# A fourth sum for the experts' outputs, two sums loaded during the last turn, and a final addition on TensorE

**Profiler page.** One profiled execution on the slowest core, in us unless ns is written; L12 is line 12 of the kernel. 1 busy time (PEld: TensorE's weight loads), 2 busy tenths in 40 slices (PEclk: granted clock), 3 DMA queues, 4 the chain that ended last, 5 costly groups with the idle time before them and its releaser, 6 DMA issues. The chain is left out here.

```text
span 2089.2 us, 32778 instructions
## 1 busy us (share of the span) xinstructions
PE 1847.1 (88%) x10400; PEld 1035.1 (50%) x10400; DVE 1280.0 (61%) x2794; ACT 982.6 (47%) x2353; POOL 466.5 (22%) x432
## 2 busy tenths in 40 slices
PE   6889999999999999999999999999999998756650
PEld 2245534564455545654565345634564455445640
DVE  4556675767666666765666656675667666323336
ACT  1447454754466254735473547454753466112213
POOL 1130033002400051005100420033001400255575
PEclk8789999999999899999999999999998999879885
DMA  5149312210202030203020212012210201259968
GB/s 157 46 153 260 91 54 80 46 37 31 93 32 62 1 112 32 57 16 112 22 67 16 80 54 56 26 58 76 51 32 20 93 16 46 92 197 262 243 101 324
DMA packets 74743, 177.87 MB, mean 85 GB/s; under 512 B 15073, under 2 KB 32737, under 8 KB 73921
## 3 DMA queue, kind: packets, MB, share of 16 engines
q1 hardware_dynamic: 48560, 105.82, 16.3%
q0 software_dynamic: 26000, 69.78, 12.0%
HBM read 86.52 MB, written 88.64 MB: 84 GB/s over the span
## 5 line engine op out<-in xcount | busy, mean ns | idle before, releaser
L1380 DVE TENSOR_REDUCE negmax<-S 128x1 f32<-128x512 f32 x512 | 323.1, 683 | 160.6 <-PE S L919 160.3
L1190 ACT ACTIVATE pT<-S 128x512 f32<-128x512 f32 x512 | 272.3, 602 | 174.0 <-PE S L933 172.2
L793 POOL DMA_INDIRECT slots<-x2s,rows x256 | 249.7, 975 | 318.5 <-DVE rows L1348 242.9
L1145 ACT ACTIVATE probs<-S,negmax 128x128 f32<-128x128 f32 (+3 forms) x512 | 266.3, 529 | 89.0 <-DVE negmax L1260 61.9
L1260 DVE TENSOR_REDUCE negmax<-S 128x2 f32<-128x256 f32 (+3 forms) x256 | 208.6, 820 | 76.9 <-PE S L1010 74.5
L770 POOL TENSOR_SCALAR varps<-mv 128x4 f32<-128x4 f32 x16 | 3.6, 228 | 1013.9 <-DVE mv L1282 1013.9
L1020 PE MATMUL T<-ident,probs 128*128 128x128 f32 x1280 | 192.6, 282 | 14.3 <-DVE probs L1269 11.5
L1020 PEld LDWEIGHTS T<-ident,probs 128*128 128x128 f32 x1280 | 144.4, 142 | 104.0 <-issue 50.7
L531 ACT COPY pT<-T 128x512 f32<-128x512 f32 (+2 forms) x192 | 153.8, 801 | 79.6 <-PE T L1020 78.3
L1269 DVE TENSOR_SCALAR probs<-probs,rrow 128x128 f32<-128x128 f32 (+3 forms) x512 | 178.5, 391 | 9.1
L1010 PE MATMUL S<-k2s,parts 64*128 64x128 f32 (+3 forms) x1536 | 178.6, 342 | 0.0
(11 more groups left out here) (183 smaller groups left out, 2668.8 us busy)
## 6 DMA issues: line engine op xcount, KB each, us to landing
cross_w<-in_expert_w_dram SPq DMA_DIRECT2D x16, 768.0 KB, 6.6
pT<-in_expert_w_dram SPq DMA_DIRECT2D x16, 768.0 KB, 6.8
slots<-zero POOLq DMA_DIRECT2D x8, 1284.0 KB, 44.9
q_parts<-q1parts SPq DMA_DIRECT2D x32, 256.0 KB, 2.4
sum<-zero POOLq DMA_DIRECT2D x8, 1024.0 KB, 15.0
v2s<-slots SPq DMA_DIRECT2D x12, 642.0 KB, 6.0
k1st<-k_parts SPq DMA_DIRECT2D x48, 128.0 KB, 4.2
q1st<-q_parts SPq DMA_DIRECT2D x96, 64.0 KB, 4.3
```

What stands on the lines that cost most here:

```text
L793: pool.indirect_dma_start(out=slots, out_offset=bass.IndirectOffsetOnAxis(ap=rows[:, t * TOPK + j:t * TOPK + j + 1], axis=0), in_=x2s[:, t ...
L1145: nc.scalar.activation(probs[:, n % 3, j, 0:w], s_slot(at, "S2", n)[:, j, 0:w], ACT.Exp, bias=negmax[:, n % 4, j:j + 1], accum_out=rowsum[ ...
L1190: nc.scalar.activation(p1[:, i // 2, 2 * (i % 2) + j, :], s_slot(at, "X", n)[:, j, :], ACT.Exp).then_inc(s_sem(at, "X", n, j), 1)
L1380: nc.vector.tensor_reduce(negmax1[:, g % 2, j, i % 2, i // 2:i // 2 + 1], s_slot(at, "M", n)[:, j, :], AX_X, ALU.max, negate=True).then_in ...
```

**Timings so far.**

| what | value |
|---|---|
| time, median of 3 runs | 2086.06 us (2085.53 to 2089.2) |
| profiled execution: its own time, its span | 2091.13 us, 2089.2 us |
| PE, DVE, ACT, POOL busy, share of the span | 88%, 61%, 47%, 22% |
| granted TensorE clock, mean | 0.935 |
| first, last of the 64 adds issued by POOL | 1867.66, 2034.70 |
| DMA share, 1850 to 1900, 1900 to 1950, 1950 to 1990 | 0.84, 0.87, 0.90 |
| POOL's waits for landed adds, 1860 to 2040 | 6.9 + 1.5 us |
| first load of a sum issued, first final addition on DVE begun | 2038.48, 2045.82 |
| in 2050 to 2089: PE busy, granted clock, DMA share | 0.00 us, 0.50, 0.80 |
| matmul of a 128x512 tile in float32, L876 (xT by supw) | 636 ns |

**Reference program.**

```python
w, idx = jax.lax.top_k(probs, TOP_K)            # 8 of 64 experts for each token
w = w / jnp.sum(w, axis=-1, keepdims=True)
...
buf = zeros((E, CAPACITY + 1, H)).at[e_flat, slot].set(x[tok])   # 128 slots an expert
gu_e = einsum('ech,ehf->ecf', buf, expert_gate_up_w)
act = silu(gu_e[..., :I]) * gu_e[..., I:]
out_e = einsum('eci,eih->ech', act, expert_down_w)
y = out_e[e_flat, slot] * w_flat[:, None]       # zero for tokens beyond the capacity
y = y.reshape(T, TOP_K, H).sum(axis=1)
x = layernorm(x + y + shared)
```

**Change tried.** A fourth sum is added, and experts take the four in turn. In the last turn the first eight experts take all four and the last eight only the first two. SP waits for the first eight adds of that turn and loads the third and fourth sum, for all batches, while the last eight adds go on; it loads the other two when these have landed. VectorE adds the fourth sum to the third as they arrive. TensorE adds this to the second sum by two products with the identity that accumulate in PSUM, and VectorE adds the first sum to the result in PSUM. POOL adds nothing any more; its last turn of adds is written out behind a loop over the turns before. The fourth sum takes 4 MB of zeros more at the start.

```diff
--- before.py
+++ after.py
@@ -33,7 +33,7 @@
 LAST_ROW = 200000
 EPS = 1e-5
 MASKED = -1e30
-YS = 3
+YS = 4
 EU = 16
 XU = 16
 XG = 4
@@ -41,8 +41,11 @@
 PU = 4
 YU = 8
 
-SUM_OF = [s % YS for s in range(EU - 1)] + [1]
+SUM_OF = [s % YS for s in range(EU)]
+SUM_OF_LAST = [s % YS for s in range(8)] + [s % 2 for s in range(EU - 8)]
 ADDED_LAST = [max(u for u in (*range(s), *range(s - EU, 0)) if SUM_OF[u] == SUM_OF[s]) for s in range(EU)]
+ADDED_IN_LAST = [max(u for u in (*range(s), *range(-EU, 0)) if (SUM_OF_LAST if u >= 0 else SUM_OF)[u] == SUM_OF_LAST[s])
+                 for s in range(EU)]
 TURNS = E // EU
 
 
@@ -361,6 +364,9 @@
                  k2s[:, 0, :, :], k2s[:, 1, :, :], parts[:, 0, :, :], parts[:, 1, :, :])]
         fin2 = [home[:, i:i + 2, :].rearrange("p a (b n) -> p (a b) n", b=2)
                 for home in (v2s[:, :, :].rearrange("p a (c n) -> p (a c) n", c=2), zT) for i in range(0, UNITS, 2)]
+        pair_sums = [T[:, :, :], G[:, :, :], S[:, 0, :, :], S[:, 1, :, :]]
+        freed = cross_w[:, :, :, :].rearrange("p a c n -> p (a c) n").rearrange("p a (t n) -> p a t n", t=NT)
+        fin3 = [freed[:, i, :, :] for i in range(B - 2)] + [x1s[:, :, :], x2s[:, :, 0:D]]
         mvf = sb("mvf", [P, B, NT, 2])
         statf = sb("statf", [P, 2, NT, 6])
         varf = sb("varf", [P, B, NT])
@@ -438,9 +444,12 @@
         e_yo = sem("e_yo")
         y_add = [sem(f"y_add{i}") for i in range(EU)]
         f_in = [sem(f"f_in{i}") for i in range(B)]
+        f_one = [sem(f"f_one{i}") for i in range(B)]
+        f_two = [sem(f"f_two{i}") for i in range(B)]
+        f_three = [sem(f"f_three{i}") for i in range(B)]
+        f_early = sem("f_early")
         f_sum = sem("f_sum")
-        f_later = sem("f_later")
-        f_later0 = sem("f_later0")
+        f_pair = sem("f_pair")
         f_stat = sem("f_stat")
         f_moments = sem("f_moments")
         f_var = sem("f_var")
@@ -695,13 +704,22 @@
                         tokens_of_next(r, s)
             for s in range(XG - 1, EU - XU, XG):
                 tokens_of_next(TURNS - 1, s)
+            def load_sum(dst, i, b, landed):
+                sp.dma_start(dst[b], sums[i][b * SEQ:(b + 1) * SEQ, :].rearrange("(p t) n -> p t n", p=P)).then_inc(landed[b], 16)
+
+            for s in range(8):
+                sp.wait_ge(y_add[s], 16 * TURNS)
+            for s in range(8, EU):
+                sp.wait_ge(y_add[s], 16 * (TURNS - 1))
+            sp.wait_ge(e_down, (TURNS - 1) * EU + 8)
+            for b in range(B):
+                load_sum(fin1, 2, b, f_two)
+                load_sum(fin3, 3, b, f_three)
             for s in range(EU):
                 sp.wait_ge(y_add[s], 16 * TURNS)
-
             for b in range(B):
-                rows = slice(b * SEQ, (b + 1) * SEQ)
-                for dst, src in ((fin, sums[0]), (fin1, sums[1]), (fin2, sums[2])):
-                    sp.dma_start(dst[b], src[rows, :].rearrange("(p t) n -> p t n", p=P)).then_inc(f_in[b], 16)
+                load_sum(fin2, 1, b, f_one)
+                load_sum(fin, 0, b, f_in)
             for b in range(B):
                 sp.wait_ge(f_norm, NT * (b + 1))
                 sp.dma_start(out[b].rearrange("(p t) d -> p t d", p=P), fin[b]).then_inc(f_out, 16)
@@ -818,37 +836,33 @@
             for kind, n in last_stage("tensor"):
                 part(LAST, kind, n)
 
-            def add(r, first_turn=False):
+            def add(r, first_turn=False, last_turn=False):
+                sum_of = SUM_OF_LAST if last_turn else SUM_OF
+                added = ADDED_IN_LAST if last_turn else ADDED_LAST
                 for s in range(EU):
 
                     pool.wait_ge(e_yo, r * EU + s + 1)
 
-                    last = ADDED_LAST[s]
+                    last = added[s]
                     if last >= 0:
                         pool.wait_ge(y_add[last], 16 * (r + 1))
                     elif not first_turn:
                         pool.wait_ge(y_add[last], 16 * r)
                     alone(pool)
-                    pool.indirect_dma_start(out=sums[SUM_OF[s]], out_offset=bass.IndirectOffsetOnAxis(ap=idx_add[:, s:s + 1], axis=0),
+                    pool.indirect_dma_start(out=sums[sum_of[s]], out_offset=bass.IndirectOffsetOnAxis(ap=idx_add[:, s:s + 1], axis=0),
                                             in_=yos[s % YU], in_offset=None, compute_op=ALU.add).then_inc(y_add[s], 16)
 
             add(0, first_turn=True)
-            with pool.Fori(1, TURNS) as r:
+            with pool.Fori(1, TURNS - 1) as r:
                 add(r)
-            def later_sums(b):
-                pool.wait_ge(f_in[b], 16 * YS)
-                nc.gpsimd.tensor_tensor(fin2[b], fin1[b], fin2[b], ALU.add).then_inc(f_later, 1)
+            add(TURNS - 1, last_turn=True)
 
             def inverse(b):
                 pool.wait_ge(f_var, b + 1)
                 nc.gpsimd.tensor_tensor(rstdf[:, b, :], varf[:, b, :], minus_half[:], ALU.pow).then_inc(f_rstd, 1)
 
-            for b in range(1, 3):
-                later_sums(b)
             for b in range(B):
                 inverse(b)
-                if b + 3 < B:
-                    later_sums(b + 3)
 
         @block.tensor
         def _(pe):
@@ -1125,6 +1139,16 @@
             up(TURNS, -1)
             down(TURNS, -1, False)
 
+            for b in range(B):
+                pe.wait_ge(f_early, b + 1)
+                pe.wait_ge(f_one[b], 16)
+                if b >= len(pair_sums):
+                    pe.wait_ge(f_sum, b - len(pair_sums) + 1)
+                for half in range(2):
+                    i = product(pair_sums[b % len(pair_sums)][:, half, :].rearrange("p (t n) -> p t n", t=2), [ident[:], ident[:]],
+                                [home[b][:, 2 * half:2 * half + 2, :] for home in (fin3, fin2)])
+                i.then_inc(f_pair, 1)
+
         @block.scalar
         def _(a):
             def evac(at, use, n, dst, bias=None):
@@ -1504,13 +1528,14 @@
                                                op0=ALU.mult, op1=ALU.mult).then_inc(f_shift, 1)
 
             for b in range(B):
-                if b == 0:
-                    v.wait_ge(f_in[0], 16 * YS)
-                    nc.vector.tensor_tensor(fin2[0], fin1[0], fin2[0], ALU.add).then_inc(f_later0, 1)
-                    v.wait_ge(f_later0, 1)
-                else:
-                    v.wait_ge(f_later, b)
-                nc.vector.tensor_tensor(fin[b], fin[b], fin2[b], ALU.add).then_inc(f_sum, 1)
+                v.wait_ge(f_two[b], 16)
+                v.wait_ge(f_three[b], 16)
+                nc.vector.tensor_tensor(fin3[b], fin1[b], fin3[b], ALU.add).then_inc(f_early, 1)
+            for b in range(B):
+                v.wait_ge(f_in[b], 16)
+                v.wait_ge(f_pair, b + 1)
+                nc.vector.tensor_tensor(fin[b], pair_sums[b % len(pair_sums)].rearrange("p h (t n) -> p (h t) n", t=2), fin[b],
+                                        ALU.add).then_inc(f_sum, 1)
                 v.wait_ge(f_sum, b + 1)
                 for t in range(NT):
                     nc.vector.bn_stats(statf[:, b % 2, t, :], fin[b][:, t, :]).then_inc(f_stat, 1)
```

**Outcome.** Run time went down by 0.98%.

The changed kernel takes 2065.22 us (median of 4 runs, 2062.28 to 2067.45) against 2087.63 us for the kernel before, a ratio of 0.9902 with a 95% interval of 0.9872 to 0.9931. It is faster by about 22 us. The prediction of 2085 us was off by 20 us, and its range of 2075 to 2097 us did not hold the time.

The account below looks back on a forecast made before the run. It took the span behind attention as a chain of DMA adds, then a loop of final additions and norms. Last turn +6.5, tail -5.6 and fourth sum -2 gave -1.1 us, so 2085 us, range 2075 to 2097.

Parts of the forecast that it names:

- I give it 2 us: Earlier turns: a fourth sum relaxes the order of adds, saving 2 us, as POOL waited on sums only 8 us.
- near full: Earlier turns: the DMA engines have little room left, so relaxing the order of adds gains only 2 us.
- The last turn: Last eight adds alternate between two sums beside 8 MB of loads; at 5.5 us a landing, the last lands 6.5 us later.
- four landings after the turn's ninth add: Last turn: the last add lands at 2022.87 plus four landings, 2044.9 at 5.5 us each.
- nothing would be lost without loads beside the adds: Last turn: with a landing of 3.7 us and no loads alongside, alternating between two sums costs nothing.
- The tail: Final additions and norms over eight batches: 8.4 us saved by a faster pace, 2.8 us given back, net gain 5.6 us.
- A pace of 3.5 us a batch: Tail: without POOL's additions and with a third less to load, steps fall from 4.7 to 3.5 us, saving 8.4 us.
- The 2.8 us: Tail: loss ahead of the first batch, where TensorE's products replace a 1.23 us addition.
- four products at 2.6 us: Tail: TensorE's four 128x512 products take 2.6 us at the table's rate, about twice that at half clock.
- The strongest rival: Last turn: landings of 8.9 us put the last add 20 us late, about 2099 us; slower by over 0.2% had chance 0.33.

**Why the prediction was wrong.**

**The main cause.** The kernel became 22 us faster because the fourth sum shortened the first three turns of experts by 29 us, from 137.6 to 108.5 us. Adds to one sum have to wait for each other's landing, which takes about 7 us there, and with three sums that chain set the pace of the whole stage. The rest of the change cost 5.5 us of that: the last turn became 12.2 us longer and the tail 6.7 shorter. The fourth sum alone, zeroed and added to but never loaded, brought the kernel from 2084.16 to 2055.84 us and the first three turns to 108.8. The same four sums with exactly the old waits took 2083.75 us, against 2080.28 for the kernel before in the same batch, and the interval of the ratio (0.9982 to 1.0048) holds 1: it is the waits and not where the adds go. The Trainium skill, "DMA: Bandwidth & Descriptors", section "Rules for kernel authors", says why such waits have to be there: an accumulating DMA reads its destination and writes it later, so another write that lands in between is lost, and one has to wait for the earlier DMA's semaphore. No run here left a wait out, so that is not shown here.

**The step that failed: "I give it 2 us".** The prediction gave the fourth sum 2 us in the turns ahead of the last, and it was worth 29. It sized it by POOL's idle time that the trace puts down to landed adds, 8 us, and by DMA engines "near full" at a share of 0.84 to 0.90. Both readings were wrong.
- POOL sat idle for 62 us in those turns, 48.7 of them put down to VectorE's outputs. VectorE was itself waiting for landed adds, through its 8 buffers, and where both engines needed the same landing the trace named for POOL the engine that finished last, as one wait read closely shows. The sign was there before the change was made. At 1939.45 us VectorE wrote one half of the buffers, `x1T`, and at 1939.98 POOL began to add from the other, `xT`: VectorE was five experts ahead and could not be what POOL waited for. The add that both needed had landed at 1939.2. VectorE's own waits for landed adds, 63.5 us in those turns where POOL had 5.4, were the other sign.
- A DMA share of 0.9 was no ceiling. With the waits relaxed the same work moved at 304 GB/s instead of 240, and the share read 1.04.

The gain has two parts. With four sums but each add waiting for the third before it, the kernel took 2073.58 us: 10 us less than with the old waits, and the three turns fell from 134.6 to 124.3. That is what it had cost that 16 experts don't divide by three, which put two adds of each turn right behind the add two before them on the same sum. Waiting for the fourth add back instead of the third gave the other 18 us. That figure is across two batches; by their ratios it is 23, by the stage in the traces 15.5.

**The last turn: right mechanism, wrong size.** The prediction had the last eight adds, alternating between two sums beside 8 MB of loads, end at four landings after the turn's ninth add, and put a landing at 5.5 us, 6.5 us in all. The chain of four is right, but it starts at the tenth add: 2022.87 us, which the prediction names for the ninth, is the tenth add's time, and the ninth was issued at 2021.00. The size of the term was off: the median landing took 7.1 us and the turn lost 12.2 us. The sum also left out the 0.8 us from a landing to the next issue. That 1987.45 + 4 x 7.1 is 2015.9, and the last add landed at 2016.0, is partly chance: the three steps from issue to issue took 7.9, 8.0 and 8.6 us, and the last landing only 4.0. With the loads put off until all adds had landed, landings were back at 3.8 us and the turn at 34.8 us instead of 45.3, so the loads are what stretched it. That nothing would be lost without loads beside the adds was nearly so: 34.8 us against 33.1 in the kernel before. The Trainium skill, "DMA: Bandwidth & Descriptors", section "Queues, rings and completion order", says that each DMA engine goes round-robin, packet by packet, between the queues it has work for; 7.1 us beside loads and 3.8 us without agree with that.

**The tail: about right, in part by luck.** Net 5.6 us were expected and 6.7 us measured. A pace of 3.5 us a batch was forecast and 3.43 came, against an average of 4.7, which saves 8.9 us over seven steps. For TensorE's late start 2.8 us were put down, and the first final addition came 9.66 us after the last landing instead of 7.43, so 2.2 us later. Three things in this want a closer look:
- What POOL's addition had cost shows in VectorE's own rows. Before, from the fourth final addition on, VectorE worked without a gap from one to the next; its small addition of epsilon to the variance took 1.33 us while POOL added and 0.17 us once POOL had no more to add, and that is the whole difference between steps of 4.4 and 3.3 us. The first three steps were longer still (4.9, 4.9 and 6.7 us). With POOL in TensorE's place the tail took 46.8 us, 4.0 less than before, so only 2.7 of the 6.7 us are TensorE's, by one execution each.
- The 2.8 us do not follow from the terms given for them: products of 2.6 us, or twice that, in place of an addition of 1.23 us give 1.4 or about 4 us. The first batch's products took 6.00 us, 4.8 more than the addition. That only 2.2 us came of it is because the load that the first batch waited for was the first to be issued and not the third, and landed 3.4 us after the last add instead of 6.2. The prediction had no such term, and that its 2.8 us came out near is luck.
- The prediction priced four products at 2.6 us at the full clock, but each shows as two matmul rows, and a batch took 3.45 us once the clock was up and 6.00 us for the first batch, after a stretch whose mean granted clock was 0.57. That is just VectorE's pace of 3.43 us; a little more work on TensorE would have set the pace of the tail.

**What the rest of the change was worth.** Last turn and tail together went from 83.9 to 89.4 us: closing two of the sums early, loading them early and the identity products did not quite pay for loading a fourth sum. Without early loads the changed kernel took 2066.84 us, with POOL in TensorE's place 2067.14, and with all of it 2065.22: none of the three can be told from another by the intervals of their ratios. The kernel with the fourth sum zeroed and added to but never loaded took 2055.84 us; it leaves out 4 MB of loads and an addition that the result needs, so it is no version to compare with.

**The strongest rival**, landings of 8.9 us in the last turn and 2099 us, did not come: with 7.1 us the last turn did lose nearly twice what was forecast, but the fourth sum's 29 us covered it.

**What to carry to other kernels.**

When operations that must not overlap are dealt to n targets in turn, their pace can be a landing divided by n, and that division is to be checked against the measured pace before any list of waits is believed: 7 us and 0.8 us over three targets is 2.6 us, near the 2.9 us that each add took (2.6 once two waits a turn for a nearer add were gone), and nowhere near the 1.87 us that POOL needs to issue one. Where one wait covers several semaphores, see whether the engine named works on the element that is being waited for; an engine that runs ahead through a ring of buffers is named for waits that it shares. Where it can be had, let the number of targets divide the length of the loop, as those two waits a turn cost 10 us here.

**What the runs showed of the hardware.**

- An indirect add of 128 rows of 1 KB lands in 3.8 us when the DMA engines do little else (64 to 70 GB/s) and in 7.1 us beside plain loads at 315 GB/s together. During the first three turns the median was 7.0 us with three sums and 7.7 with four, yet the pace rose.
- The DMA share stood at 0.89 over a stretch that was bound by the latency of its transfers and not by what they moved: 240 GB/s there, 304 once the waits were relaxed.
- VectorE's addition over 128x4 numbers took 0.17 us at the end of the tail and 1.33 us beside an addition of 128x1024 on POOL, ending each time as POOL's did. What holds it there was not tried.
- The times of most of these kernels spread widely: 2070.21 to 2094.3 us over 10 runs of the changed kernel with waits for the third add back, 2073.49 to 2093.29 over 10 with the old waits on four sums, 2071.26 to 2094.62 over 19 of the kernel before. Waits for the third add back or nearer are not the only case, as the changed kernel with POOL's additions spread too (2059.59 to 2077.79 over 7), and without early loads (2057.53 to 2068.69 over 4). The fourth sum alone gave 2054.17 to 2057.55, but over 4 runs only. Why was not tried.
